# A two-layer model on one core: the orders of several engines' work, the value products ahead of the turning among them

## The edit

It moves pieces of work within the programs of the engines:

- TensorE, in each beat: `local_values` of beat u-3 now stands ahead of `local_transposes` of beat u-2.
- VectorE: the sums of squares are a function of their own, and that of the last tile, with the scaling of the third tile, now stands behind the first gated product (`gate_up`); some reciprocals of the local attention stand elsewhere in their beat.
- ScalarE: in a beat, the exponential of beat 2 stands ahead of the copy of the turned probabilities, other exponentials behind the normalization of the retention's input; the two halves of the last tanh are in two beats; one exponential of the latent attention is a step later.
- SyncE, experts: a tile's rows are fetched ahead of its first weights, and the loads of what is added at the end are spread; a wait for stored results stands three tiles later.
- The end: the last sum is VectorE's in place of GpSimd's, and the stores of the output are issued by ScalarE in place of SyncE.

```diff
@@ -623,10 +623,6 @@
             sp.wait_ge(table, 1)
 
             def fetch(u):
-                e = sp.value_load(ex_i[0:1, u:u + 1], min_val=0, max_val=E - 1)
-                if u >= NW:
-                    sp.wait_ge(up, u - NW + 1)
-                sp.dma_start(m_w1[u % NW], I["m_w1"][bass.ds(e * P, P), :]).then_inc(w1_in[u % NW], 16)
                 r = sp.value_load(row_i[0:1, u:u + 1], min_val=0, max_val=E * REG)
                 if u == 0:
                     for k in range(TOPK):
@@ -635,6 +631,10 @@
                 if u >= NX:
                     sp.wait_ge(y_out[u % NX], 16 * (u // NX))
                 sp.dma_start(m_xin[:, u % NX, :], S["rows"][bass.ds(r, P), :]).then_inc(x_in[u % NX], 16)
+                e = sp.value_load(ex_i[0:1, u:u + 1], min_val=0, max_val=E - 1)
+                if u >= NW:
+                    sp.wait_ge(up, u - NW + 1)
+                sp.dma_start(m_w1[u % NW], I["m_w1"][bass.ds(e * P, P), :]).then_inc(w1_in[u % NW], 16)
                 if u >= NW:
                     sp.wait_ge(dn, u - NW + 1)
                 sp.dma_start(m_w2[u % NW], I["m_w2"][bass.ds(e * P, P), :]).then_inc(w2_in[u % NW], 16)
@@ -642,12 +642,14 @@
                 if u == 17:
                     sp.wait_ge(outD, doneD["lo", LAST, 1])
                     sp.dma_start(S["s2"][LAST], s2).then_inc(s2_kept, 16)
+                fetch(u)
+                if u == 20:
                     sp.wait_ge(s2_kept, 16 * B)
                     sp.wait_ge(x1_kept, 16 * B)
-                fetch(u)
-                if u >= 20 and u % 4 == 0 and u // 4 - 5 < B:
-                    i = u // 4 - 5
+                i = u // 4 - 5
+                if 0 <= i < B and u % 4 == 0:
                     sp.dma_start(m_kept[2 * i], S["x1"][i].rearrange("p t c -> p (t c)")).then_inc(kept_in, 16)
+                if 0 <= i < B and u % 4 == 2:
                     sp.dma_start(m_kept[2 * i + 1], S["s2"][i].rearrange("p t c -> p (t c)")).then_inc(kept_in, 16)
 
             for i in range(NX):
@@ -657,12 +659,6 @@
                     sp.wait_ge(m_gated, b - 5)
                 for k in range(TOPK):
                     sp.dma_start(m_acc[b % 6][:, k], acc_v[k, b]).then_inc(acc_in[b], 16)
-                if b >= 3:
-                    sp.wait_ge(total, b - 2)
-                    sp.dma_start(out_v[b - 3], m_kept[2 * (b - 3)].rearrange("p (t c) -> p t c", t=NT)).then_inc(stored, 16)
-            for b in range(B - 3, B):
-                sp.wait_ge(total, b + 1)
-                sp.dma_start(out_v[b], m_kept[2 * b].rearrange("p (t c) -> p t c", t=NT)).then_inc(stored, 16)
             sp.wait_ge(stored, 16 * B)
 
         @block.tensor
@@ -1054,10 +1050,10 @@
                         for i in range(2):
                             pe.wait_ge(norm_x, NT * b + 2 * i + 2)
                             pair_transposes("x1T", b, i, lambda t, c: xn[:, t, c * P:(c + 1) * P])
+                    if s.ahead and u >= 3:
+                        local_values(k + 1, u - 3)
                     if s.ahead and 2 <= u < 2 * NT + 2:
                         local_transposes(k + 1, u - 2)
-                    if s.ahead and u >= 3:
-                        local_values(k + 1, u - 3)
                     if s.last and u == 0:
                         by_token(b - 1, 3)
                     if s.last and u == 2:
@@ -1221,7 +1217,7 @@
             def local_turned(b, w):
                 k = 0 if w // 2 else 1
                 ps = takeA("PT", b, w)
-                if w == 0 and 1 <= b <= B:
+                if w == 0 and b >= 1:
                     act.wait_ge(mmD, DJ["w2", b - 1, 1] + 1)
                 if w == 1:
                     act.wait_ge(rinv_rdy, NT * b + 3)
@@ -1262,11 +1258,10 @@
                     act.wait_ge(outD, doneD["a", b, c - 2] if c >= 2 else doneD["a", b - 1, NHC - 1])
                 nc.scalar.activation(gl_of(b)[c % 2][0:n], ps[0:n, 0:T], ACT.Gelu, bias=W["b1"][0:n, 1, c:c + 1]).then_inc(outA, 1)
 
-            def final_tanh(b):
-                for i in range(2):
-                    two = slice(2 * i, 2 * i + 2)
-                    act.wait_ge(outD, doneD["w2", B + b, i])
-                    nc.scalar.activation(z[:, two, :], cur[b % 2][:, two, :], ACT.Tanh, scale=0.5).then_inc(fin_silu, 1)
+            def final_tanh(b, i):
+                two = slice(2 * i, 2 * i + 2)
+                act.wait_ge(outD, doneD["w2", B + b, i])
+                nc.scalar.activation(z[:, two, :], cur[b % 2][:, two, :], ACT.Tanh, scale=0.5).then_inc(fin_silu, 1)
 
             def tokens_norm(b):
                 act.wait_ge(shift_rdy, b + 1)
@@ -1339,7 +1334,7 @@
                         gelu(k, c)
                     if s.ahead and c == 0:
                         heads_in(k + 1, 1)
-                    if s.behind and c == 0 and not s.last:
+                    if s.behind and c == 1 and not s.last:
                         latent_exp(b - 1, PAIRS - 1)
                     if s.last and c == 1:
                         values_out(b - 1, 2)
@@ -1360,24 +1355,28 @@
                     if s.lat and u == 5:
                         tokens_in(b, 0)
                         tokens_in(b, 1)
+                    if s.ahead and u == 2:
+                        local_exp(k + 1, u)
                     if s.ahead and 2 <= u < 2 * NT + 2:
                         local_turned(k + 1, u - 2)
                     if s.lat and u == 4:
                         tokens_norm(b)
-                    if s.ahead and u < 2 * NT:
-                        local_exp(k + 1, u)
-                    if s.lat and 7 <= u:
-                        latent_exp(b, u - 7)
-                    if s.lat and u == 1:
-                        final_tanh(b)
-                    if s.last and u == 2:
-                        attn_in(b - 1, 0)
-                        attn_in(b - 1, 1)
                     if s.prep and u == 2:
                         if k == -1:
                             act.wait_ge(ret_in, 16 * (2 + len(ret_weights)))
                         norm_in("zaT", k + 1, 0, zaT, W["rln"])
                         norm_in("zaT", k + 1, 1, zaT, W["rln"])
+                    if s.ahead and u < 2 * NT and u != 2:
+                        local_exp(k + 1, u)
+                    if s.lat and 7 <= u:
+                        latent_exp(b, u - 7)
+                    if s.lat and u == 1:
+                        final_tanh(b, 0)
+                    if s.lat and u == (1 if s.last else 2):
+                        final_tanh(b, 1)
+                    if s.last and u == 2:
+                        attn_in(b - 1, 0)
+                        attn_in(b - 1, 1)
                     if s.ret and u in (3, 5, 7, 9):
                         ret_squares(k, u // 2 - 1)
                     if s.ret and u in (6, 8, 10):
@@ -1420,9 +1419,14 @@
                         act.wait_ge(y_out[(w - NY) % NX], 16 * ((w - NY) // NX + 1))
                     nc.scalar.activation(m_y[:, w % NY, :], m_py(w), ACT.Copy, scale=m_xin[:, w % NX, D:D + 1]).then_inc(yc, 1)
                 late_in(2 * u + 1)
-            for b in range(B):
-                act.wait_ge(both, b + 1)
-                nc.scalar.activation(m_acc[b % 6][:, 0], m_acc[b % 6][:, 0], ACT.Silu).then_inc(silu, 1)
+            for b in range(B + 2):
+                if b < B:
+                    act.wait_ge(both, b + 1)
+                    nc.scalar.activation(m_acc[b % 6][:, 0], m_acc[b % 6][:, 0], ACT.Silu).then_inc(silu, 1)
+                if b >= 2:
+                    w = b - 2
+                    act.wait_ge(total, w + 1)
+                    act.dma_start(out_v[w], m_kept[2 * w].rearrange("p (t c) -> p t c", t=NT)).then_inc(stored, 16)
 
         @block.gpsimd
         def _(pool):
@@ -1571,10 +1575,6 @@
                 if u in (4, 6, 8):
                     causal(LAST, 3 + u // 2)
 
-            for b in range(B):
-                pool.wait_ge(m_gated, b + 1)
-                nc.gpsimd.tensor_tensor(m_kept[2 * b], m_kept[2 * b], m_kept[2 * b + 1], ALU.add).then_inc(total, 1)
-
         @block.vector
         def _(dve):
             nd, ns = [0], [0]
@@ -1629,6 +1629,8 @@
                     last = nc.vector.tensor_tensor(o2[:, :, :, to], o1[:, :, :, of], St[:, t, :, to].unsqueeze(2).broadcast_to((P, 2, 8, 32)), ALU.mult)
                 step(last)
                 nc.vector.tensor_tensor(o1, o1, Ct[:, t].unsqueeze(2).broadcast_to((P, 2, 8, DH)), ALU.mult).then_inc(rot_rdy, 1)
+
+            def square_sums(b, t):
                 dve.wait_ge(outA, doneA["qk", b, t])
                 nc.vector.tensor_reduce(ssq[:, t, :], heads(sq[:, t % 2, :], 16), AX.X, ALU.add).then_inc(ssq_rdy, 1)
 
@@ -1945,6 +1947,7 @@
                         shifted_stats(k)
                     if s.ahead and t:
                         rotary_parts(k + 1, t - 1)
+                        square_sums(k + 1, t - 1)
                     if s.ret:
                         ret_rotary(k, t)
```

(11 more changed lines are left out.)

## The computation

```python
x = L0_attn_x                                 # 8 x 512 x 256
xn = _layernorm(x)
s = retention(xn)                             # 4 heads, 64 keys, 128 values, chunks
g = silu(local_transformer(xn))               # 2 sublayers: rotary attention in windows of 128
                                              # (8 heads of 64), then a gated feed-forward of 682
x = x + s * g
xn = _layernorm(x)
s = latent_attention(xn)                      # 16 heads, latent of 64, causal
g = silu(mixture_of_experts(xn))              # 8 experts of 256 -> 1024 -> 256, the best 2 of each token
return x + s * g
```

## The kernel as it stood

| | before |
|---|---|
| median of 3 runs | 2946.49 us (2946.45 to 2949.92) |
| profiled execution, its own time | 2950.02 us |
| its span | 2947.9 us |
| mean granted clock of TensorE | 0.965 |
| TensorE (PE) busy | 2737.2 us, 93% |
| VectorE (DVE) busy | 1551.8 us, 53% |
| ScalarE (ACT) busy | 1229.0 us, 42% |
| GpSimd (POOL) busy | 1067.1 us, 36% |
| TensorE's share of the chain that ended last | 75% |
| TensorE busy from 1300 to 2150 us | 800.75 of 850 us |
| DMA from 2560 to 2720 us | 338 GB/s, busy share 0.91 |

### One profiled run, no edit

The page is one execution under the profiler, slowest core; times in us unless marked ns, Lnnn a source line. Parts: engine busy times, 40 slices in busy tenths (PEclk is TensorE's granted clock), DMA queues, the critical chain, the costliest instruction groups (busy, mean ns, idle before and its releaser), DMA issues.

```text
span 2947.9 us, 41979 instructions
## 1 busy us (share of the span) xinstructions
PE 2737.2 (93%) x15582; PEld 1848.3 (63%) x15582; DVE 1551.8 (53%) x3722; ACT 1229.0 (42%) x2281; POOL 1067.1 (36%) x734
## 2 busy tenths in 40 slices
PE   6999999999999999999999999999988899999992
PEld 4575756666575656556555555555554588888992
DVE  6555566565655547576767666676754420000004
ACT  4444444535344444444544445454543241222221
POOL 5424243443424244353535444453532221111113
PEclk8999999999999999999999999999989799999996
DMA  3000000000001012001010101010100467999896
GB/s 138 11 17 24 26 22 33 15 26 15 25 23 48 26 42 67 15 4 51 4 51 4 51 4 51 4 51 4 40 22 29 183 250 286 337 339 351 326 325 207
DMA packets 85907, 261.83 MB, mean 89 GB/s; under 512 B 10668, under 2 KB 49916, under 8 KB 67020
## 3 DMA queue, kind: packets, MB, share of 16 engines
q1 hardware_dynamic: 79228, 241.38, 22.6%
q0 software_dynamic: 6480, 17.77, 1.6%
HBM read 210.81 MB, written 44.11 MB: 86 GB/s over the span
## 4 chain that ended last, share of the span: by engine, by line
PE 75%; DVE 9%; DMA 6%; POOL 4%; issue 3%; SPq 2%; ACT 2%; POOLq 0%; DVEq 0%; ACTq 0%
PE s_pD L710 21%; PE s_pA L710 18%; PE s_pD L1164 7%; PE s_pA L1149 6%; PE s_pA L760 3%; PE s_pD L864 3%; PE s_pA L769 3%; PE s_pD L782 3%; DMA s_w_w<-rows_s 3%; DVE s_pairs L1746 2%; PE s_pA L749 1%; DMA s_z<-s_cur 1%; PE s_pA L874 1%; POOL s_qk L1479 1%; DVE s_qk L1648 1%
## 5 line engine op out<-in xcount | busy, mean ns | idle before, releaser
L1479 POOL TENSOR_TENSOR s_qk<-s_qk,s_rrec 128x1024 f32<-128x1024 f32 (+1 forms) x128 | 221.0, 1726 | 589.6 <-DVE s_rrec L1654 589.5
L710 PE MATMUL s_pA<-s_w_wqkv,s_curT 128*128 128x512 f32 x768 | 353.7, 601 | 5.6 <-ACT s_curT L1194 3.7
L710 PEld LDWEIGHTS s_pA<-s_w_wqkv,s_curT 128*128 128x128 f32 x768 | 142.3, 191 | 176.2 <-issue 162.7
L1218 ACT ACTIVATE s_qk<-s_qk,s_mx 128x256 f32<-128x256 f32 (+1 forms) x512 | 240.1, 473 | 24.9 <-DVE s_mx L1648 24.0
L1746 DVE TENSOR_SCALAR s_pairs<-s_pD 128x1024 f32<-128x1024 f32 (+1 forms) x192 | 193.6, 1039 | 105.8 <-PE s_pD L864 105.5
L2105 DVE COPY s_w_wo<-s_pD 128x256 f32<-128x256 f32 x71 | 30.1, 423 | 412.8 <-PE s_pD L1135 412.8
L1569 POOL DMA_INDIRECT acc_s<-s_w_w,s_sq x71 | 68.6, 966 | 470.8 <-ACT s_w_w L1421 463.5
L1473 POOL TENSOR_TENSOR s_rinv<-s_ssq,s_half 128x16 f32<-128x16 f32 x64 | 222.8, 3482 | 0.0
L710 PE MATMUL s_pD<-s_zT,s_w_w 128*120 128x512 f32 (+1 forms) x384 | 190.2, 620 | 20.0 <-DVE s_pairs L1688 20.0
L864 PE MATMUL s_pD<-s_mixer 32*128 32x512 f32 (+3 forms) x1024 | 184.0, 476 | 24.9 <-DVE s_pairs L1746 21.7
L1438 POOL TENSOR_TENSOR s_rs<-s_ve,s_half 128x4 f32<-128x4 f32 x40 | 41.0, 1026 | 440.1 <-DVE s_ve L1610 439.4
(11 more groups left out here) (269 smaller groups left out, 5777.6 us busy)
## 6 DMA issues: line engine op xcount, KB each, us to landing
s_qkT<-in_m_w SPq DMA_DIRECT2D x48, 1024.0 KB, 5.3
s_v_tm<-in_m_w SPq DMA_DIRECT2D x24, 1024.0 KB
s_rot<-in_m_w SPq DMA_DIRECT2D x24, 1024.0 KB, 6.4
s_w_wqkv<-in_m_w SPq DMA_DIRECT2D x23, 1024.0 KB
s_qk<-in_m_w SPq DMA_DIRECT2D x23, 1024.0 KB, 5.6
s_w_w<-rows_s SPq DMA_DIRECT2D x71, 129.0 KB
s_cur<-in_x SPq DMA_DIRECT2D x8, 512.0 KB, 3.6
xn_s<-s_cur SPq DMA_DIRECT2D x8, 512.0 KB, 2.6
```

Of the source, the lines that this page charges most:

```text
L710: last = nc.tensor.matmul(out, lhs(c), rhs(c), start=(c == 0), stop=(c == n - 1))
L1218: last = nc.scalar.activation(pi, pi, ACT.Exp, scale=-1.0, bias=mx[:, u, i:i + 1], accum_out=rsum[:, u, i:i + 1])
L1479: nc.gpsimd.tensor_tensor(pi, pi, rrec[:, u, :].unsqueeze(2).broadcast_to((P, 4, 256 - lo)), ALU.mult).then_inc(p_rdy, 1)
```

## Expected

TensorE, busy for 93% of the span, was taken as the bound, so only its idle time and the end could be won. 9 + 7 + 12 + 8 = 36 us, less a few: 2946.5 - 34 = 2912 us, range 2895 to 2930.

## Measured

Run time went down by 2.2%.

The changed kernel takes 2884.12 us (median of 4 runs, 2879.87 to 2885.08); the kernel before took 2946.47 us beside it (2946.33 to 2949.92). The ratio is 0.9783, with a 95% interval of 0.9766 to 0.9800: 62.4 us faster.

What follows compares the result with a forecast made beforehand.

Steps and rivals of the forecast that it cites:

- the three places: The stages, the experts and the end, where the change was to shorten TensorE's idle time: 9 + 7, 12 and 8 us.
- The experts: Expert tiles: 6.8 us return from the wait behind a store, 5 of 10.1 us from rows queued behind weights; 12 us.
- The gated products: Feed-forward in the stages: 22.7 us of waits shrink, but VectorE then waits for GpSimd between first and second product; 9 us.
- The turning: Turning of probabilities in the stages: values' products ahead shorten 14.7 + 17.8 us of waits, the engines' loop remains; 7 us.
- ScalarE's new order: Stages: the later order of the exponentials and tanh halves, counted as nothing.
- The end: Kernel's end: stores on ScalarE's queue free the loads and VectorE's sum is shorter; together 8 us, bounded by 12 MB traffic.
- The way to slower: Products wait for ScalarE's copy of turned probabilities in some 128 beats, 0.5 us each: 64 us, about 2982 us; chance 0.05.

## Looking back

### Why the prediction was wrong

It said faster by 34 us, 2912 us in a range of 2895 to 2930; the kernel became 62.4 us faster, 2884.12 us. The direction and each of the three places were right, and nearly every term was too small.

**The main cause of the outcome** is that waits of TensorE went which the orders of other engines had made, and with them the half clock behind them (1.2 instead of 2.4 GHz); two of them are half of the gain. With token rows fetched ahead of the tile's weights alone, the kernel before took 2932.35 us, 14.1 less, and with a sum of squares and a scaling moved behind the first gated product alone, 2930.42 us, 16.0 less. The products with the values ahead alone gave 8.4 us, loads spread among the expert tiles alone nothing measurable, the end 10.1 us by the traces, ScalarE's order some 5 us by the kernel without it. These add up to some 53 of 62 us; the rest is not told apart, as each of the three parts that were run alone has an interval of about 5 us either way.

**The experts, 12 us counted, 16 to 22 by the traces** (22.0 against the kernel before, 17.3 against two kernels that left them alone). This step failed: it called the queue nearly full, because 338 GB/s went through it, and gave back only 5 of 10.1 us of waits. With only the order of the fetch changed, a window of 160 us held 363 GB/s with TensorE busy in all of it, and the experts took 546.7 us, where the whole change has 545.7. The 338 GB/s were measured while TensorE, the consumer, waited, so they were its rate and not the queue's limit. The waits also cost twice: 16 products behind a wait of 4.02 us took 6.40 us and those behind one of 2.69 us 4.84, instead of 3.62.

**The gated products, 9 us counted, about 15** (16.0 by the times, 14.6 by the traces). This step failed too. The 22.7 us are the largest group of waits and not, as it said, the longest single wait, which lasts 9.5 us and stands elsewhere. It halved the gain because VectorE would then wait for GpSimd ahead of the last scaling. It does, 44.8 us in all instead of 12.1, but that hardly reaches TensorE: it waits 2.8 us for gated products instead of 22.7. And it forgot the half clock: behind one wait of 3.53 us, a stretch of 10 us ran at a granted clock of 0.83. The clock has two levels, 2.4 and 1.2 GHz, so by estimate about 3.4 us of the ten were at the lower. With that change alone TensorE's busy time in five stages of the second pass fell by 7.3 us, and its idle time by 9.5. The Trainium skill, page "TensorE: Matmul & The Clock Gate", Part 1, says that activity releases the throttle; the trace agrees in that the 10 us after that stretch, with TensorE busy throughout, have a granted clock of 1.00.

**The turning, 7 us counted, 8.4 alone.** The size was right for the kernel before, and the account was not. The wait "without a named releaser" was taken as part of a loop that would remain. For 11.5 of its 17.8 us it was a PSUM bank that ScalarE still read for a normalization, which it began late because an exponential stood between it and a copy that waited; for the other 6.3 us it was a bank that ScalarE still copied, behind a half of a tanh. ScalarE's new order was counted as nothing, and this step failed: with it and the places of some reciprocals taken back, the changed kernel took 2888.86 us, some 5 more, and stages of the first pass 130.58 instead of 129.74 us. And in the changed kernel the products ahead, the part that gives the change its name, bring nothing measurable: with the turning first again it took 2879.35 us. By the traces they still shorten the first pass, by 8.1 us; the second pass was 6.3 us longer with them, which one profile of each can't tell from the spread.

**The end, 8 us counted, 10.1 in the traces** (53.7 to 43.6 us). The account fits the traces and the size was somewhat low; no run of its own separates the queue from the sum.

**The way to slower**, products that wait for ScalarE's copy in each of 128 beats, showed in 9.0 us of waits in all, where 64 were priced.

### What to carry to other kernels

A load that is small and waited for first belongs ahead of large ones in its queue, even where the queue looks full: look whether the consumer was busy in that window before the rate is called a limit. Price a wait of TensorE with the half clock behind it, by the rows of the products that follow. And where a wait has no named releaser, look at who still reads the PSUM bank that the product writes next. Two reorderings that shorten the same wait can bring less together than one by one: a stage of the first pass, 131.84 us, fell by 1.26 with the products ahead alone, by 1.42 with all of the change but them, and by 2.10 with all of it.

### What the hardware showed

At the end of the kernel before, VectorE's additions of 128x1024 took 1.2 us, but up to 3.4 us while GpSimd made its sums of the same size, 2.3 to 3.3 us each. All six additions that began during such a sum ended 1.07 to 1.09 us after it, so they stood still until it was done. One of them (timeline):

```profile
2912.90 3.27 POOL L1576 TENSOR_TENSOR s_mixer<-s_mixer 128x1024 f32<-128x1024 f32 x1 [2.30 <-DVE s_mixer L2121]
2913.88 3.37 DVE L2121 TENSOR_TENSOR s_mixer<-s_mixer,s_v_tm 128x1024 f32<-128x1024 f32 x1
```

With that sum on VectorE, all of its 24 operations there took 1.2 us each. Both kernels (one fence each; line, shape, count, busy us, mean ns):

```profile
L2117 DVE TENSOR_TENSOR s_w_wqkv<-s_w_wqkv 128x1024 f32<-128x1024 f32 x1 | 3.3, 3265 | 0.2 <-DMA s_w_wqkv<-acc_s 0.2
L2121 DVE TENSOR_TENSOR s_mixer<-s_mixer,s_v_tm 128x1024 f32<-128x1024 f32 x1 | 3.4, 3370 | 0.0
```

```profile
L2131 DVE TENSOR_TENSOR s_mixer<-s_mixer 128x1024 f32<-128x1024 f32 x6 | 7.3, 1225 | 0.2
L2125 DVE TENSOR_TENSOR s_w_wqkv<-s_w_wqkv 128x1024 f32<-128x1024 f32 x1 | 1.2, 1217 | 0.0
```

So VectorE did half as many operations again in less time, 24 in 28.3 us against 16 in 28.9. The Trainium skill, page "GPSIMD Engine Reference", section 1 (Specifications), says that GpSimd's path to SBUF is shared with VectorE, with contention when VectorE's instruction has two SBUF inputs; these rows agree.
